# Graph attention and mixture of experts on one core: a quarter of the messages aggregated as high and low parts, expert weights streamed

## The chip, the cores and the metric

The kernel runs on one core of one Trainium2 chip. A core has a matrix engine (TensorE, PE in the profile, with its weight loads as PEld), a vector engine (VectorE, DVE), an engine for activations and copies (ScalarE, ACT), a general engine (GpSimd, POOL) that here also issues the indirect transfers, and SyncE (SP), which issues the other transfers. Each works through its own queue in order; semaphores tie them together. The metric is device time in microseconds (us), lower is better.

## The reference, cut to what matters

```python
def gnn(x, src, dst, W, attn, W_out):          # x layer-normed, (6250, 256)
    h = einsum('ni,hid->nhd', x, W)            # 4 heads of 64
    e = leaky_relu(<h[src], a_src> + <h[dst], a_dst>, 0.2)      # 100000 edges, sorted by dst
    alpha = exp(e - segment_max(e, dst)[dst])
    msg = alpha / segment_sum(alpha, dst)[dst] * h[src]
    return segment_sum(msg, dst).reshape(N, 256) @ W_out
def ffn(t, router_w, w1, b1, w2, b2):          # 8 experts, top 2, all computed for all tokens
    c = combine weights of softmax(t @ router_w.T), top 2, normalised
    for e in range(8):
        t_out += c[:, e] * (gelu(t @ w1[e] + b1[e]) @ w2[e] + b2[e])
x = x + gnn(layernorm(x), ...)
x = x + ffn(layernorm(x), ...)
```

Everything is in float32.

## The kernel before

A first part (up to about 92 us) norms the nodes, writes a row of 260 numbers per node to a table in DRAM (four heads of 64 values and one score) and cuts the sorted edges into tiles of 128 edges, each of which belongs to one block of 125 destination nodes. The second part works in iterations over batches of 16 tiles (BT), 52 batches (NBAT). For batch b:

- GpSimd gathers the 16 tiles' source rows from the table, one indirect transfer a tile, into one of three rings. `gathers(b, q)` issues a quad of four and waits until TensorE has aggregated the same quad of batch b - 3. GpSimd's queue is, for iteration `it`, the four quads of batch `it + 3`; in one iteration of each group of blocks the power instruction of `deviations` stands between two quads (at q = 1 for groups 1 to 11, and for group 0).
- In iteration b - 1 TensorE, VectorE and ScalarE work out the attention weights of batch b (`front`, `inside`, `across`, `whole`, `argument` on VectorE, at tile slots k = 2, 3, 5, 7 and 9; TensorE's `chain` at slots 3, 5, 7 and 9, the last being a transpose of `rho` that also waits for the one-hots of slot 8), and VectorE multiplies the gathered rows by them, a quad at each of the slots 11 to 14 (`message`).
- In iteration b TensorE aggregates tile k at slot k: one product of the tile's one-hot matrix of destinations with its 128x260 messages, added into one of three PSUM banks (`aggregate`). ScalarE then copies a bank to SBUF and clears the next (`evacuate`); the product of tile t waits for the clearing after tile t - 2. `onehot(b, q)` on VectorE makes the one-hots of a quad.
- Beside it runs the second layer for groups of three blocks (`GB`), 17 groups, three iterations (48 slots) each: group p has iterations 7 + 3p to 9 + 3p (`START`, `place`). Hidden layers of expert e + 1 stand at steps 0 and 2 of each six slots, as products of high and low halves: `exact` makes six single-pass products of 376 columns from `w1h`, `w1l`, `xTh`, `xTl` (F32R tensors); output products stand at steps 1, 3 and 4. The same slots prepare the next group (`prepare`): on VectorE the variance stands at slot 21 of 48, the norm at 24, the best two experts at 36 and their differences at 37. `behind(g)` puts all of that six slots later for group 12 on. In iterations 0 to 6 there is no expert, only the preparation of group 0 from iteration 4 on.
- SyncE fetches a batch's indices two iterations ahead (`fetch`), loads and stores rows of x and y, and loads the raw `w1` once; ScalarE rounds it to `w1h` (L1440) and VectorE subtracts (`low_w1`, L1046) in iterations 0 and 1. Both halves of all eight experts stay in SBUF.

The order on each engine is written out by hand: per iteration and slot first `edges`, then the second layer's work, or the other way round at four slots (`FIRST`). In the trace an iteration can be recognised by TensorE's L1110, which opens it; aggregation is L1148, a gather L747.

## Time and profile before

| | |
|---|---|
| median of 3 runs | 1513.32 us (1512.67 to 1517.61) |
| profiled execution | 1516.25 us |
| its span, first to last instruction | 1514.1 us |
| busy: PE, PEld, DVE, ACT, POOL | 1382.1, 1121.5, 1108.4, 986.0, 841.6 us |
| TensorE's granted clock, mean | 0.955 |
| moved by DMA | 174.78 MB, 115 GB/s |

Busy time on PE is the time in which a matmul is under way. The matmuls overlap, so the price of one is read from the starts of successive ones, not from its own duration.

### The profile page before, as it was taken

The numbers are of one execution on the slowest core, as the hardware profiler recorded it, in microseconds if no ns is written. First come the engines' busy times: TensorE is split into PE (matmuls) and PEld (weight loads), VectorE is DVE, ScalarE is ACT, GpSimd is POOL, SyncE is SP. The second block draws the span as 40 slices with busy tenths as digits, with TensorE's granted clock in tenths as the row PEclk, the third lists the DMA queues.
The fourth block names the chain that finished last, engine by engine and source line by source line (L and its number), as shares of the span: only waits on it lengthen the run. The fifth ranks groups of instructions, "written<-read, shape, count | busy, mean of one in ns | idle before, by whom it ended". The sixth has DMA issues, their size and how long they took to land.

```text
span 1514.1 us, 28779 instructions
## 1 busy us (share of the span) xinstructions
PE 1382.1 (91%) x7177; PEld 1121.5 (74%) x7177; DVE 1108.4 (73%) x3057; ACT 986.0 (65%) x2522; POOL 841.6 (56%) x886
## 2 busy tenths in 40 slices
PE   5935775899999999999999999999999999999998
PEld 4723444687888888788878788878787878787887
DVE  6625765778787878787878787878787878777543
ACT  3723664676777777676767676767676767677732
POOL 1347777766666666666666666656565656561000
PEclk9975787899999999999999999999999999999999
DMA  9564654434343444444444444444444343474000
GB/s 223 142 192 121 193 149 118 141 102 125 107 122 111 121 115 120 114 118 117 121 114 119 115 115 119 117 117 112 121 109 129 104 129 100 132 89 66 1 18 18
DMA packets 89816, 174.78 MB, mean 115 GB/s; under 512 B 22471, under 2 KB 56081, under 8 KB 89625
## 3 DMA queue, kind: packets, MB, share of 16 engines
q0 software_dynamic: 40448, 111.89, 29.6%
q1 hardware_dynamic: 48103, 60.78, 13.4%
q8 instruction: 64, 1.05, 0.3%
q14 instruction: 95, 0.78, 0.2%
q10 hardware_dynamic: 1106, 0.27, 0.1%
HBM read 159.26 MB, written 14.43 MB: 115 GB/s over the span
## 4 chain that ended last, share of the span: by engine, by line
PE 68%; issue 7%; DVE 7%; ACT 7%; POOL 3%; ACTq 2%; DMA 0%; DVEq 0%; POOLq 0%
PE agg_ps L1148 23%; PE ob L1223 18%; PE hb L1177 15%; POOL ring L747 3%; PE kbank L1110 3%; PE ob L1259 3%; DVE ring L855 2%; ACT acc L1377 2%; PE ob L1229 2%; ACT agg_ps L1380 1%; ACTq L660 1%; PE kbank L1125 1%; ACT L1391 1%; DVE oh L792 1%; PE kbank L1124 1%
## 5 line engine op out<-in xcount | busy, mean ns | idle before, releaser
L747 POOL DMA_INDIRECT ring<-table,srcE x832 | 809.6, 973 | 475.3 <-PE agg_ps L1148 233.8
L1148 PE MATMUL agg_ps<-ring,oh 128*128 128x260 f32 x1664 | 550.3, 424 | 18.2 <-ACT agg_ps L1380 14.7
L1377 ACT COPY acc<-agg_ps x831 | 307.4, 370 | 178.7 <-PE agg_ps L1148 108.8
L1223 PE MATMUL ob<-w_sb,hT 128*125 128x256 f32 x1600 | 410.3, 381 | 1.7
L1380 ACT COPY agg_ps<-zc 128x260 f32 x832 | 314.7, 378 | 98.6 <-ACT acc L1377 3.2
L1148 PEld LDWEIGHTS agg_ps<-ring,oh 128*128 128x128 f32 x1664 | 290.9, 199 | 79.2 <-issue 41.2
L1223 PEld LDWEIGHTS ob<-w_sb,hT 128*125 128x125 f32 x1600 | 296.8, 188 | 53.8 <-issue 8.6
L855 DVE TENSOR_TENSOR ring<-ring,kbank 128x1024 f32<-128x1024 f32 x208 | 245.0, 1215 | 51.9 <-ACT ring L1399 51.7
L1409 ACT ACTIVATE hT<-hb,b_sb 128x375 f32<-128x375 f32 (+1 forms) x272 | 154.0, 566 | 123.3 <-PE hb L1177 122.0
L992 DVE SCALAR_TENSOR_TENSOR y<-ob,cmb,y 125x256 f32<-125x256 f32 x400 | 189.2, 476 | 45.1 <-PE ob L1223 41.7
L1177 PE MATMUL hb<-xTh,w1l 128*128 128x376 f32 (+1 forms) x544 | 186.3, 424 | 0.0
L792 DVE TENSOR_TENSOR oh<-kbank,relE 128x512 f32<-128x512 f32 x208 | 141.6, 681 | 41.6 <-PE kbank L1110 41.2
L1177 PE MATMUL hb<-xTl,w1h 128*128 128x376 f32 (+1 forms) x544 | 136.5, 332 | 0.0
L1177 PE MATMUL hb<-xTh,w1h 128*128 128x376 f32 (+1 forms) x544 | 135.3, 330 | 0.0
L1177 PEld LDWEIGHTS hb<-xTh,w1l 128*128 128x128 f32 x544 | 102.2, 191 | 15.3
L1177 PEld LDWEIGHTS hb<-xTh,w1h 128*128 128x128 f32 x544 | 97.4, 188 | 0.0
L1177 PEld LDWEIGHTS hb<-xTl,w1h 128*128 128x128 f32 x544 | 97.2, 189 | 0.0
L1110 PEld LDWEIGHTS kbank<-d,OT 128*128 128x128 bf16 x832 | 56.4, 97 | 53.0 <-issue 34.8
L1110 PE MATMUL kbank<-d,OT 128*128 x832 | 65.8, 174 | 27.8 <-DVE oh L792 15.1
L755 POOL TENSOR_TENSOR rstd<-mv,root_ 125x3 f32<-125x3 f32 (+1 forms) x17 | 14.8, 871 | 112.6 <-DVE mv L921 112.4
L1409 ACT ACT_TABLE_LOAD x50 | 64.2, 1283 | 1.3 <-issue 0.4
L486 PE MATMUL bank<-wcat,xnT 128*125 128x264 f32 x200 | 57.0, 410 | 5.0 <-DVEq L325 2.9
(280 smaller groups left out, 1341.4 us busy)
## 6 DMA issues: line engine op xcount, KB each, us to landing
OT<-relb_d SPq DMA_DIRECT2D x52, 512.0 KB
ring<-table,srcE POOLq DMA_INDIRECT x832
y<-in_x_dram SPq DMA_DIRECT2D x50, 125.0 KB
out_dram<-y SPq DMA_DIRECT2D x50, 125.0 KB
table<-hrow SPq DMA_DIRECT2D x25, 227.5 KB
acc<-in_x_dram SPq DMA_DIRECT2D x2, 1568.0 KB
acc<-in_L_ffn_w_dram SPq DMA_DIRECT2D x1, 2048.0 KB, 11.5
w_sb<-in_L_ffn_w_dram SPq DMA_DIRECT2D x1, 2048.0 KB, 12.0
```

What stands on the lines that cost most here:

```text
L486: m = T.matmul(bank[2 + b % 3][0:Q, 0:WIDE], xnT[:, b % 2, k, :], wcat[:, k, :], start=k == 0, stop=k == KC - 1)
L747: pool.indirect_dma_start(out=rings[b % RING][:, k, :], out_offset=None, in_=table[:, :], in_offset=bass.IndirectOffsetOnAxis(ap=srcE[:, t ...
L792: v.tensor_tensor(oh[:, (4 * b + q) % OHQ], iota_ps.unsqueeze(1).to_broadcast([P, 4, P]), relE[:, t0:t0 + 4].unsqueeze(2).to_broadcast([P, ...
L855: v.tensor_tensor(m, m, al.to_broadcast([P, 4, H, DH]), ALU.mult).then_inc(S["msg"], 1)
L992: v.scalar_tensor_tensor(y[0:Q, u, i, :], o[0:Q, 0:D], cmb[0:Q, u, i, e:e + 1], y[0:Q, u, i, :], ALU.mult, ALU.add).then_inc(S["ya"], 1)
L1110: m = T.matmul(D_ps[:, t * 3 * H:(t + 1) * 3 * H], OT[:, t * P:(t + 1) * P], d3[:, bass.ds(block_of[half][j], 3 * H)], start=True, stop=True)
L1148: T.matmul(aggf[:, bass.ds(bank_of[k // 8][k % 8], ROW)], oh[:, (4 * b + q) % OHQ, k % 4, :], rings[b % RING][:, k, :], start=False, stop= ...
L1177: t = T.matmul(out_, a, b_, start=j == 0, stop=j == len(terms) - 1)
L1223: t = T.matmul(o[0:Q, 0:D], hT[:, e % 2, f, cols], w2_sb[:, e, f, :], start=f == 0, stop=f == KC - 1)
L1377: A.copy(accf[:, bass.ds(row_of[h][k % 8], ROW)], aggf[:, bass.ds(closed[h][k % 8], ROW)]).then_inc(S["ev"], 1)
L1380: A.copy(aggf[:, bass.ds(coming[h][k % 8], ROW)], zc[:, 0:1].to_broadcast([P, ROW])).then_inc(S["zr"], 1)
L1409: A.activation(hT[:, e % 2, f, 0:w], hbank[f][:, 0:w], ACT.Gelu, bias=b1_sb[:, e, f:f + 1]).then_inc(S["gl"], 1)
```

## The change

Tiles 12 to 15 of a batch, its last quad, are no longer aggregated as one f32 product each. ScalarE copies the quad's messages (128x1040) into an F32R tensor `high`, at slot 3 of the iteration that aggregates them. GpSimd subtracts that from the messages into a second one, `low`, between the first and the second quad of gathers of its iteration. At slots 12 to 15 TensorE makes two products a tile, of `low` and of `high`, with one-hots that stand in an F32R tensor of their own, `ohr`; the first of them waits for `low`. The first three quads are aggregated as before.

To make room in SBUF, the two halves of `w1` don't stay there. They are split an expert at a time in slots 8 to 22, written to a DRAM tensor `w1_d` by SyncE (512 KB an expert), and loaded again by SyncE for every group and expert (136 loads of 512 KB) into a ring of three, 14 slots ahead of the hidden layer or, by SyncE's wait, once the hidden layer three experts back is done.

```diff
@@ -66,6 +66,7 @@
     tab_d = internal("tab_d", (5, GT), I32)
+    w1_d = internal("w1_d", (NE * P, 2 * KC * D))
@@ -73,7 +74,8 @@
         wout_sb = sb("wout_sb", [P, KC, D])
-        w1h, w1l = (sb(n, [P, NE, KC, D], F32R) for n in ("w1h", "w1l"))
+        RW = 3
+        w1x = sb("w1x", [P, RW, 2, KC, D], F32R)
         w2_sb = sb("w2_sb", [P, NE, KC, D])
@@ -593,7 +595,10 @@
             ring4 = [a[:, :, :].rearrange("p k (h w) -> p k h w", h=H) for a in rings]
-            oh = s2("oh", [P, OHQ, 4, P])
+            SQ = 3
+            oh = s2("oh", [P, SQ, 4, P])
+            ohr = s2("ohr", [P, QUADS - SQ, 4, P], F32R)
+            high, low = (s2(n, [P, QUADS - SQ, 4, ROW], F32R) for n in ("high", "low"))
             OT = s2("OT", [P, BT * P], BF16)
@@ -645,11 +650,13 @@
                 "lk init am zr otc D e eT x1m X CC CBp rho rT arg wm sc al oh msg rs agg ev "
-                "w1c w1l on tt oc pj x1 va sq xk tu uh ul rt lgc dif exr cm ct cc cs b2 yb yd yi h1 gl y2 ya st tops").split()}
+                "w1c w1l on tt oc pj x1 va sq xk tu uh ul rt lgc dif exr cm ct cc cs b2 mh ml yb yd yi h1 gl y2 ya st tops").split()}
             W1AT = 33
             ld_w1, ld_ffn, ld_b2 = sem("ld_w1"), sem("ld_ffn"), sem("ld_b2")
+            w1_st = [sem(f"w1_st{r}") for r in range(RW)]
+            w1_ld = [sem(f"w1_ld{r}") for r in range(RW)]
             fld = [sem(f"fld{r}") for r in range(RING)]
@@ -671,6 +678,11 @@
             behind = lambda g: 6 if g >= 12 else 0
+            HIGH_AT = {3: 3}
+            SPLIT1 = {BT // 2 + 2 * e: e for e in range(NE)}
+            LOAD1 = {BT * START + 6 * n - 20: n for n in range(NE * GROUPS)}
+            assert max(SPLIT1) + 2 < W1AT
@@ -710,6 +722,19 @@
                             sp.dma_start(out[bass.ds(rows_[i], Q), :], y[0:Q, u, i, :]).then_inc(y_st[u], 16)
+                    def store_w1(e):
+                        sp.wait_ge(S["w1l"], e + 1)
+                        sp.dma_start(w1_d[e * P:(e + 1) * P, :], w1x[:, e % RW].rearrange("p s k n -> p (s k n)").bitcast(F32)).then_inc(w1_st[e % RW], 16)
+                    def load_w1(n):
+                        r, e = n % RW, n % NE
+                        if n == 0:
+                            for q in range(RW):
+                                sp.wait_ge(w1_st[q], 16 * len(range(q, NE, RW)))
+                        if n >= RW:
+                            sp.wait_ge(S["h1"], 2 * (n - RW + 1))
+                        sp.dma_start(w1x[:, r].rearrange("p s k n -> p (s k n)").bitcast(F32), w1_d[e * P:(e + 1) * P, :]).then_inc(w1_ld[r], 16)
@@ -731,6 +756,11 @@
                                 load_x(p + 1)
+                        for sl in range(it * BT, (it + 1) * BT):
+                            if sl - 1 in SPLIT1:
+                                store_w1(SPLIT1[sl - 1])
+                            if sl in LOAD1:
+                                load_w1(LOAD1[sl])
                     store_y(GROUPS - 1)
@@ -754,8 +784,15 @@
+                    def low_parts(b, q):
+                        j = q - SQ
+                        pool.wait_ge(S["mh"], (QUADS - SQ) * b + j + 1)
+                        gp.tensor_tensor(low[:, j], rings[b % RING][:, 4 * q:4 * q + 4, :], high[:, j], ALU.subtract).then_inc(S["ml"], 1)
                     for it in range(-RING, LAST):
                         for q in range(QUADS):
+                            if q == 1 and 0 <= it < NBAT:
+                                low_parts(it, 3)
                             p, s0 = place(it)
@@ -789,7 +826,7 @@
                         t0 = b * BT + 4 * q
-                        v.tensor_tensor(oh[:, (4 * b + q) % OHQ], iota_ps.unsqueeze(1).to_broadcast([P, 4, P]),
+                        v.tensor_tensor(oh[:, q] if q < SQ else ohr[:, q - SQ], iota_ps.unsqueeze(1).to_broadcast([P, 4, P]),
                                         relE[:, t0:t0 + 4].unsqueeze(2).to_broadcast([P, 4, P]), ALU.is_equal).then_inc(S["oh"], 1)
@@ -1043,7 +1080,7 @@
                         dve.wait_ge(S["w1c"], e + 1)
-                        v.tensor_tensor(w1l[:, e, :, :], w1raw[:, e, :, :], w1h[:, e, :, :], ALU.subtract).then_inc(S["w1l"], 1)
+                        v.tensor_tensor(w1x[:, e % RW, 1], w1raw[:, e, :, :], w1x[:, e % RW, 0], ALU.subtract).then_inc(S["w1l"], 1)
@@ -1066,8 +1103,8 @@
                     def blocks(it, k):
-                        if it == 1 and k < NE:
-                            low_w1(k)
+                        if it * BT + k in SPLIT1:
+                            low_w1(SPLIT1[it * BT + k])
                         elif it == 2 and k == 5:
@@ -1145,8 +1182,16 @@
                             pe.wait_ge(S["zr"], t - 1)
-                        T.matmul(aggf[:, bass.ds(bank_of[k // 8][k % 8], ROW)], oh[:, (4 * b + q) % OHQ, k % 4, :], rings[b % RING][:, k, :],
-                                 start=False, stop=True, skip_group_check=True).then_inc(S["agg"], 1)
+                        bank_ = aggf[:, bass.ds(bank_of[k // 8][k % 8], ROW)]
+                        if q < SQ:
+                            T.matmul(bank_, oh[:, q, k % 4, :], rings[b % RING][:, k, :],
+                                     start=False, stop=True, skip_group_check=True).then_inc(S["agg"], 1)
+                        else:
+                            j = q - SQ
+                            if k % 4 == 0:
+                                pe.wait_ge(S["ml"], (QUADS - SQ) * b + j + 1)
+                            T.matmul(bank_, ohr[:, j, k % 4, :], low[:, j, k % 4, :], start=False, stop=False, skip_group_check=True)
+                            T.matmul(bank_, ohr[:, j, k % 4, :], high[:, j, k % 4, :], start=False, stop=True, skip_group_check=True).then_inc(S["agg"], 1)
@@ -1181,12 +1226,14 @@
                             pe.wait_ge(S["init"], 4)
-                            pe.wait_ge(S["w1l"], NE)
                             pe.wait_ge(S["ul"], TC(g, len(parts(g)) - 1))
                             pe.wait_ge(S["gl"], HC(g, e, f) - 2)
+                        r = (NE * g + e) % RW
+                        if f == 0:
+                            pe.wait_ge(w1_ld[r], 16 * ((NE * g + e) // RW + 1))
                         fs = slice(f * P, (f + 1) * P)
-                        exact(hbank[f][:, 0:w], [(w1h[:, e, k, fs], w1l[:, e, k, fs]) for k in range(KC)],
+                        exact(hbank[f][:, 0:w], [(w1x[:, r, 0, k, fs], w1x[:, r, 1, k, fs]) for k in range(KC)],
                               [(xTh[:, u, k, 0:w], xTl[:, u, k, 0:w]) for k in range(KC)]).then_inc(S["h1"], 1)
@@ -1387,6 +1434,13 @@
+                    def high_parts(b, q):
+                        j = q - SQ
+                        act.wait_ge(S["msg"], QUADS * b + q + 1)
+                        if b > 0:
+                            act.wait_ge(S["agg"], BT * (b - 1) + 4 * q + 4)
+                        A.copy(high[:, j], rings[b % RING][:, 4 * q:4 * q + 4, :]).then_inc(S["mh"], 1)
                     def table_of_exp():
@@ -1437,7 +1491,9 @@
                         act.wait_ge(ld_w1, 16)
-                        A.copy(w1h[:, e, :, :], w1raw[:, e, :, :]).then_inc(S["w1c"], 1)
+                        if e >= RW:
+                            act.wait_ge(w1_st[e % RW], 16 * (e // RW))
+                        A.copy(w1x[:, e % RW, 0], w1raw[:, e, :, :]).then_inc(S["w1c"], 1)
@@ -1457,10 +1513,14 @@
                                 evacuate(it, k)
-                            if it == 0 and k >= BT - NE:
-                                high_w1(k - BT + NE)
+                            if it * BT + k in SPLIT1:
+                                high_w1(SPLIT1[it * BT + k])
                             elif it == NBAT and k == 0:
                                 evacuate_last()
+                            if k in HIGH_AT:
+                                b = it
+                                if 0 <= b < NBAT:
+                                    high_parts(b, HIGH_AT[k])
                             if k == 9 and it + 1 < NBAT and p is not None:
                             if k == 10 and it + 1 < NBAT:
```

## Rows read from the trace of the kernel before

**Rows 1.** The page's first part: busy us, share of the span, instructions.

```profile
PE 1382.1 (91%) x7177; PEld 1121.5 (74%) x7177; DVE 1108.4 (73%) x3057; ACT 986.0 (65%) x2522; POOL 841.6 (56%) x886
```

**Rows 2.** Windows: length, busy PE, PEld, DVE, ACT, POOL (instructions), clock, DMA.

```profile
900.00:976.00 76.00, 75.03 (x403) 61.98 (x402) 60.79 (x167) 54.38 (x138) 47.44 (x50) 1.00 0.41 117
```

**Rows 3.** Waits from 900 to 1053 us: total us, times, longest.

```profile
POOL ring L747 <- PE agg_ps L1148: 32.0, 22, 2.4
```

**Rows 4.** Timeline of TensorE from 922 us: start, us, what [idle before <- releaser].

```profile
922.28 0.70 PE L1148 MATMUL agg_ps<-ring,oh 128*128 128x260 f32 x2
922.63 0.69 PE L1177 MATMUL hb<-xTh,w1l 128*128 128x376 f32 x2
...
923.51 0.50 PE L1177 MATMUL hb<-xTh,w1h 128*128 128x376 f32 x2
923.85 0.60 PE L1148 MATMUL agg_ps<-ring,oh 128*128 128x260 f32 x2
924.28 1.04 PE L1223 MATMUL ob<-w_sb,hT 128*125 128x256 f32 x4
```

**Rows 5.** Timeline at an iteration's end, VectorE and TensorE.

```profile
853.35 0.69 DVE L792 TENSOR_TENSOR oh<-kbank,relE 128x512 f32<-128x512 f32 x1
...
854.46 0.78 PE L1110 MATMUL kbank<-d,OT 128*128 x8
```

**Rows 6.** Groups by line on GpSimd: busy us, mean ns | idle before.

```profile
L228 POOL TENSOR_SCALAR_AFFINE_SELECT ident<-ident 128x128 f32<-128x128 f32 x1 | 0.3, 288 | 0.2 <-POOL ident L226 0.2
...
L230 POOL MEMSET onesP<- 128x128 f32 x1 | 0.2, 198 | 0.0
```

**Rows 7.** Timeline of GpSimd and TensorE before the full phase.

```profile
92.87 0.95 POOL L747 DMA_INDIRECT ring<-table,srcE  x1 [36.71 <-POOLq L191]
...
145.21 3.83 PE L1148 MATMUL agg_ps<-ring,oh 128*128 128x260 f32 x8
...
157.35 0.95 POOL L747 DMA_INDIRECT ring<-table,srcE  x1 [0.30 <-issue]
...
260.60 0.89 POOL L755 TENSOR_TENSOR rstd<-mv,root_ 125x3 f32<-125x3 f32 x1
...
262.84 1.09 PE L1229 MATMUL ob<-ident,xn 125*128 125x125 f32 x4 [10.57 <-DVE xn L927]
```

**Rows 8.** Timeline of VectorE and GpSimd around one gather.

```profile
919.21 0.96 DVE L898 TENSOR_TENSOR xn<-acc,rden 125x768 f32<-125x768 f32 x1
...
919.55 1.43 POOL L747 DMA_INDIRECT ring<-table,srcE  x1 [0.30 <-issue]
```

**Rows 9.** Timeline of a group's second and third iteration, slots 3 to 9.

```profile
863.33 0.95 POOL L747 DMA_INDIRECT ring<-table,srcE  x1 [0.30 <-issue]
...
864.58 0.15 DVE L915 TENSOR_TENSOR mv<-stat 125x3 f32<-125x3 f32 x1
...
866.02 0.18 DVE L827 TENSOR_TENSOR Xm<-kbank,kmask 64x32 f32<-64x32 f32 x1 [0.47 <-PE kbank L1125]
...
868.00 0.67 DVE L792 TENSOR_TENSOR oh<-kbank,relE 128x512 f32<-128x512 f32 x1
...
869.25 0.28 PE L1128 MATMUL kbank<-ident,rho 64*128 64x64 f32 x1
...
888.50 0.94 POOL L747 DMA_INDIRECT ring<-table,srcE  x1 [0.30 <-issue]
...
890.53 0.18 DVE L953 TENSOR_TENSOR dif<-lg,top 125x24 f32<-125x24 f32 x1
...
892.54 0.68 DVE L792 TENSOR_TENSOR oh<-kbank,relE 128x512 f32<-128x512 f32 x1
...
893.65 0.27 PE L1128 MATMUL kbank<-ident,rho 64*128 64x64 f32 x1
```

**Rows 10.** Groups by line on ScalarE: busy us, mean ns | idle before.

```profile
L1440 ACT CAST w1h<-acc 128x512 fp32r<-128x512 f32 x8 | 4.9, 614 | 0.0
```

**Rows 11.** DMA issues: count, KB each, median us to landing.

```profile
acc<-in_L_ffn_w_dram SPq DMA_DIRECT2D x1, 2048.0 KB, 11.5
```

## Prediction

> **What bounds the kernel now.** I read the page first: TensorE is busy for 91% of the span, more than any other engine [rows 1]. Then the stretches: over three iterations of 16 tiles in the full phase TensorE is busy 75.03 of 76.00 us, VectorE 60.79, ScalarE 54.38 [rows 2]. From iteration 7 to 51, then, what TensorE is spared can be won. GpSimd is not the bound there: its gathers wait 32.0 us for TensorE in two groups of iterations, six in all, 5.3 us in each [rows 3]. I looked last at the timeline of the phase before, iterations 0 to 6, because its span differs: there the gathers run without a pause and TensorE waits.
>
> The change has two effects on an iteration, four cheaper products on TensorE and one long instruction on GpSimd, and I follow each.
>
> **Four cheaper products.** A tile's aggregation is one f32 product of 260 columns in two passes. From its start at 923.85 to the next product is 0.43 us [rows 4]. In its place come two single-pass products of 260 columns. The nearest row is the hidden layer's, also single-pass, of 376 columns: its last two take 0.34 us, 0.17 each [rows 4]. By columns that is 0.12, and a tile costs 0.24; if columns don't count it is 0.34. I take 0.25, as the hidden products follow one another at little over what their columns ask. Entering such a run costs something too: tile and hidden layer together take 1.57 us (922.28 to 923.85), less 0.43 is 1.14, where six at 0.17 make 1.02 [rows 4]. So a tile that stands alone among f32 products saves 0.43 - 0.25 - 0.09 = 0.09, and one next to a hidden layer 0.18. The order by hand puts hidden layers at steps 0 and 2 of six. Of the tiles 12 to 15 that makes four neighbours in a group's first iteration (0.72 us) and two in its second and third (0.54 each).
>
> Not all of it arrives. VectorE's one-hots of tile 15 end at 853.35 + 0.69 = 854.04, and TensorE's next iteration, which waits for them, begins at 854.46 [rows 5]. The row of the one-hots shows no idle time ahead of it: VectorE can't come earlier because TensorE does, so in the first iteration 0.42 us can be used. Three iterations give 0.42 + 0.54 + 0.54 = 1.50, one 0.50, and 45 give **22.5 us**. At 0.34 a tile they give 16, at 0.24 with no cost of entering 30.
>
> **The long instruction on GpSimd: what it costs there.** No row has a subtraction of two SBUF tensors of 1040 columns on GpSimd. Its rows are a select with one input, 288 ns for 128 columns, and a memset with none, 198 [rows 6]; an input costs 90 ns. Two inputs would be 378 ns, or 3.1 us for 1040 columns if nothing of it is a fixed start; the two inputs alone, with the start and the writing free, are 1.5. I take 2.4, between them and near the one-input select scaled by columns (2.34). The Trainium skill (GPSIMD Engine Reference, Performance versus the Vector engine) gives 4497 ns for an f32 add of 2048 columns, an estimate of 2.28 us here; the sum would be some 3 us smaller by it. In the full phase 2.4 us fits into the 5.3 that GpSimd waits.
>
> **The front.** In iterations 0 to 5 it doesn't fit. The low part of iteration b stands in GpSimd's queue behind the first four gathers of batch b+3, and TensorE's tile 12 of batch b now waits for it. Gathers begin at 92.87, one each 1.25 us; the 52nd, the last ahead of the first low part, starts at 157.35 [rows 7]. TensorE has run tiles 9 to 12 of that iteration by 149.04 (145.21 + 3.83) [rows 7]. It will stand until 158.3 + 2.4 = 160.7, and again in each iteration after, since GpSimd then needs 20 + 2.4 us for 16 gathers and a low part. What ends this stretch now is GpSimd's power instruction of the first group, at 260.60 behind the 132nd gather; TensorE's first transposes after it start at 262.84, having waited 10.57 us [rows 7]. Six low parts will stand ahead of it, so it moves by 6 x 2.4 = **14.4 us** (9 to 19 with 1.5 to 3.1), and all behind it moves along. Later GpSimd's slack covers the low part: it ends about tile 9, tile 12 needs it.
>
> **What queues behind it on VectorE.** While VectorE subtracts or multiplies two SBUF tensors, GpSimd is held up: the gather issued at 919.55, 0.34 us into the 0.96 us of such an instruction, takes 1.43 us, and it ends 0.81 after that instruction did, where others take 0.95 in all [rows 8]. The engines thus share something that one holds at a time. I expect the same the other way round: VectorE's instructions with two SBUF inputs will wait for a low part that has begun. By the Trainium skill (SBUF — State Buffer, Who interferes with whom), the pair of ports that GpSimd shares with VectorE is held for a whole instruction, and an instruction of VectorE with two SBUF inputs stands against one of GpSimd that reads SBUF. The trace agrees in the one direction that it has.
>
> So I ask what VectorE does in these 2.4 us. In a group's second iteration the low part would run from 864.28 (863.33 + 0.95) to 866.7. The seven small instructions of the variance begin at 864.58, the first with both inputs in SBUF [rows 9]: 2.1 us late. Of that VectorE had 0.47 to spare ahead of 866.02, so 1.65 are left; its one-hots end at 870.3 in place of 868.67, and TensorE's transpose that needs them, now at 869.25, waits 1.05 us [rows 9]. In the third iteration the low part runs from 889.44 to 891.84 and meets the difference of the logits at 890.53, 1.3 us late; the one-hots end at 894.5, TensorE's transpose at 893.65 waits 0.85 [rows 9]. In the first iteration there is only the maximum behind the scans, a fraction of a microsecond that VectorE has to spare. Variance and differences stand at these steps for groups 1 to 11; from group 12 on they come six steps later, outside the low part. So 11 x (1.05 + 0.85) = **20.9 us** (0 if VectorE doesn't wait; with a low part of 3.1 us each stall is 0.7 longer, 36).
>
> **What I cost at nothing.** ScalarE's high part: a cast of 512 columns takes 614 ns [rows 10], so 1040 take at most 1.25 us, behind tile 3's evacuation; TensorE needs the next evacuation only two tiles on, and ScalarE idles 21.6 of 76 us [rows 2]. Without that cover it would be 52 x 1.25 = 65 us. The weights: 136 loads of 512 KB from SyncE's queue, each issued 14 to 16 tiles ahead of use, of which 48 take 76 us; the load of 2048 KB took 11.5 us [rows 11], so a quarter of it 2.9. In SyncE's queue they stand behind the fetch of an iteration, and a load's wait (for a hidden layer two slots earlier) is over before the next fetch. Uncovered, 2.9 us each would make 394 us. Splitting the weights earlier, with eight stores, falls into the front, where GpSimd sets the pace. The one-hots only change their tile.
>
> **Sum.** 1516.25 (a span of 1514.1 and 2.15 around it) - 22.5 + 14.4 + 20.9 = 1529.0. The median of the runs is 2.9 below the profiled execution's time, so I predict **1526 us**, 0.8% slower. Its own range is 1514 to 1536, from the ends of the terms.
>
> **Rivals.** First, VectorE doesn't wait for GpSimd, since only gathers have been seen to wait: -22.5 + 14.4 gives 1508 in the profile and 1505 in the median, faster. It decides where the stalls fall below 8.1 us, 0.37 in each of the 22 iterations. For it: the small instructions need the shared thing for a moment only, and might slip in. Against it: the gather's 0.48 us. Second, the low part is slower, 3.1 us or more: front 18.6, stalls 36, sum +32, a median of 1545; from about 5 us GpSimd sets the pace of the full phase as well. For it: no row with two inputs. Third, the single-pass products win nothing at this width, because the load of the one-hots ahead of each sets their pace: the 22.5 are gone and the median is 1549. Against it: 0.17 us for 376 columns, load included [rows 4].
>
> **How the numbers follow.** Forecast 0.58, no waiting 0.27, slow low part 0.10, no gain 0.05. A difference of 0.3% (4.5 us) is about what a measurement of this kernel can tell. The forecast's terms may still add up to no change (0.12 of its 0.58) or less (0.04); of the first rival 0.21 are faster, 0.06 the same. So faster 0.25, same 0.18, slower 0.57. The range runs from just below the first rival to a little above the forecast's own, 1502 to 1538; what lies outside are the slow rivals and the tail of the fast one.
>
> **What would show it.** The two new products of a tile start 0.12 apart. The subtraction's row on GpSimd has a mean near 2.4 us. TensorE waits for it at tile 12 in the first iterations, about 12 us in iteration 0, and the transposes of 262.84 come near 277. Three iterations take 0.4 us more than now up to group 11 (1.9 - 1.5) and 1.5 less after. The variance's first instruction and the difference of logits are late or long by 1 to 2 us, and the transpose of 869.25 is released by the one-hots. If VectorE shows no such delay, the first rival holds; if iterations of late groups are no shorter, the third.

## The result, and the profile of the changed kernel

The changed kernel takes **1562.85 us** in the median of 8 runs (1559.48 to 1566.09); the kernel before, in runs beside it, 1515.56 (8 runs, 1511.61 to 1517.61). The ratio is 1.0317, with an interval from 1.0300 to 1.0334: 47 us slower, where the prediction had 1526 and at most 1538. The profiled execution has a span of 1558.8 us.

First the busy line of the changed kernel's page, against [rows 1]:

```profile
PE 1361.9 (87%) x7177; PEld 1105.5 (71%) x7177; DVE 1163.9 (75%) x3057; ACT 1034.5 (66%) x2574; POOL 968.3 (62%) x938
```

TensorE does 20 us less, so the products did get cheaper. VectorE is "busy" for 55 us more although it got no new work in the full phase: instructions that are held count as busy.

**The products.** Timeline of TensorE around one of the new tiles, between a hidden layer and an f32 output product (start, us, what):

```profile
722.46 0.52 PE L1222 MATMUL hb<-xTh,w1x 128*128 128x376 f32 x2
722.82 0.28 PE L1193 MATMUL agg_ps<-low,ohr 128*128 128x260 f32 x1
722.93 0.28 PE L1194 MATMUL agg_ps<-high,ohr 128*128 128x260 f32 x1
723.16 1.13 PE L1270 MATMUL ob<-w_sb,hT 128*125 128x256 f32 x4
```

The two products start 0.11 us apart, and 0.34 us after the first the next work begins, where the f32 tile between the same neighbours had 0.43 [rows 4].

**GpSimd.** The two large groups of GpSimd, by line:

```profile
L777 POOL DMA_INDIRECT ring<-table,srcE x832 | 811.1, 975 | 394.1 <-issue 216.5 <-PE agg_ps L1187 113.8 <-POOLq L193 34.6
L790 POOL TENSOR_TENSOR low<-ring,high 128x1040 fp32r<-128x1040 f32 x52 | 124.9, 2403 | 37.0 <-ACT high L1442 36.1
```

A low part takes 2.403 us; the prediction took 2.4 from [rows 6].

**The front.** Timeline of GpSimd and TensorE before the full phase, against [rows 7]:

```profile
156.73 2.39 POOL L790 TENSOR_TENSOR low<-ring,high 128x1040 fp32r<-128x1040 f32 x1
159.35 0.58 PE L1193 MATMUL agg_ps<-low,ohr 128*128 128x260 f32 x1 [13.38 <-POOL low L790]
...
250.78 0.58 PE L1193 MATMUL agg_ps<-low,ohr 128*128 128x260 f32 x1 [6.03 <-POOL low L790]
...
270.51 2.39 POOL L790 TENSOR_TENSOR low<-ring,high 128x1040 fp32r<-128x1040 f32 x1
...
272.85 0.89 POOL L785 TENSOR_TENSOR rstd<-mv,root_ 125x3 f32<-125x3 f32 x1
...
274.89 0.65 PE L1276 MATMUL ob<-ident,xn 125*128 125x125 f32 x4 [0.23 <-DVE xn L964]
```

TensorE stands 13.4 us for the first low part. The power instruction moved from 260.60 to 272.85 and the transposes from 262.84 to 274.89, 12 us; the instruction that ends batch 7's attention weights, `argument`, starts 14.7 us later than before (297.58 for 282.91). The 2.7 us between the two are no longer GpSimd's queue. In iteration 6 `rho` on VectorE, the maximum of the two second scans with both inputs in SBUF, which takes 0.28 us before, is held beside the next low part (VectorE and GpSimd):

```profile
293.52 3.00 DVE L869 TENSOR_TENSOR rho<-FR 64x128 f32<-64x128 f32 x1
...
293.99 2.38 POOL L790 TENSOR_TENSOR low<-ring,high 128x1040 fp32r<-128x1040 f32 x1
```

**The full phase** is where the forecast broke. I took the distance of one `argument` to the next: three iterations take 2.0 us more than before, and no less in late groups (34.9 us behind at batch 38, 45.2 at batch 51). In a group's second iteration, all engines:

```profile
734.04 0.95 POOL L777 DMA_INDIRECT ring<-table,srcE  x1 [0.30 <-issue]
...
734.35 0.14 DVE L857 COPY EX<-EX 4x1 f32<-4x1 f32 x1
734.42 3.00 DVE L858 TENSOR_SCALAR DG<-ident,tt_ 4x4 f32<-4x4 f32 x1
...
735.00 2.39 POOL L790 TENSOR_TENSOR low<-ring,high 128x1040 fp32r<-128x1040 f32 x1
...
737.46 0.27 DVE L859 TENSOR_SCALAR ohF<-iotaR,masks 4x128 f32<-4x128 f32 x1
...
737.79 0.30 PE L1161 MATMUL kbank<-CC,selT 4*64 4x32 f32 x2 [1.64 <-DVE ohF L859]
...
738.06 0.14 DVE L952 TENSOR_TENSOR mv<-stat 125x3 f32<-125x3 f32 x1
```

`DG` is a multiply of 4x4 numbers, a `tensor_scalar`. In the kernel before it takes 0.21 us, 0.39 after the start of the same gather [rows 9]:

```profile
863.72 0.21 DVE L821 TENSOR_SCALAR DG<-ident,tt_ 4x4 f32<-4x4 f32 x1
```

Here it takes 3.00. It begins 0.58 us before the low part's row and ends 0.03 after it. TensorE waits 1.64 us at step 7 for the one-hot behind it. The variance (L952), where the prediction had the hold, starts only when all is over. From group 12 on the variance is elsewhere, and VectorE is held all the same (VectorE and GpSimd, a second iteration of a late group):

```profile
1205.62 2.72 DVE L854 SCALAR_TENSOR_TENSOR tt_<-EX,masks 4x1 f32<-4x1 f32 x1
...
1205.93 2.39 POOL L790 TENSOR_TENSOR low<-ring,high 128x1040 fp32r<-128x1040 f32 x1
```

In the third iteration it is the difference of the logits, as foreseen; between `topf`, a cast that runs during the low part in its usual 0.15 us, and TensorE's step 9:

```profile
761.86 2.42 POOL L790 TENSOR_TENSOR low<-ring,high 128x1040 fp32r<-128x1040 f32 x1
...
762.74 0.15 DVE L989 CAST topf<-topi 125x6 f32<-125x6 uint32 x1
762.92 1.41 DVE L990 TENSOR_TENSOR dif<-lg,top 125x24 f32<-125x24 f32 x1
...
766.76 0.27 PE L1165 MATMUL kbank<-ident,rho 64*128 64x64 f32 x1 [0.66 <-DVE oh L829]
```

To see which steps lose, I cut each iteration at two instructions of TensorE, the transpose of step 9 and that of step 3 (L1128 and L1118 before), and took means of their distances from batch 9 to batch 38, nine or ten of each kind, in us. "Into second" runs from step 9 of a group's first iteration to step 9 of its second. Six experiments that are told below stand beside the two kernels:

| kernel | into second: 9 to 3, 3 to 9 | into third | into first | sum of three |
|---|---|---|---|---|
| before | 16.36, 10.66 | 14.57, 9.88 | 14.68, 10.29 | 76.4 |
| changed | 16.36, **12.95** | 14.15, 10.61 | 14.12, 10.27 | 78.5 |
| e7, products alone | 16.36, 10.66 | 14.52, 9.88 | 14.65, 10.11 | 76.2 |
| e13, a product more | 16.34, 10.66 | 14.53, 9.88 | 14.85, 9.99 | 76.2 |
| e9a, lighter messages | 15.73, 10.66 | 14.38, 9.87 | 14.67, 9.89 | 75.2 |
| e10a, that and lighter clearing | 15.42, 10.66 | 13.65, 9.88 | 13.98, 9.78 | 73.4 |
| e14a, exponentials first | 16.13, 10.67 | 14.47, 9.89 | 14.68, 10.05 | 75.9 |
| e14b, that and the products | 15.68, 10.67 | 14.44, 9.88 | 14.64, 9.94 | 75.3 |

From step 3 to 9 the changed kernel loses 2.29 us in the second iteration and 0.73 in the third. Of these 3.0 us, 1.0 comes back in the stretches from 9 to 3 into the third and the first; 2.0 stay. And from 9 to 3, where the four cheaper products stand, the stretch "into second" is as long as before, to a hundredth of a microsecond.

TensorE's clock is no cause. From 400 to 1500 us the granted clock is 1.00 before and 0.99 in the changed kernel, nearly all of it the higher of its two levels (1.2 and 2.4 GHz); the mean is lower (0.943 for 0.955) mainly by the front, where TensorE waits.

### The profile page after: what moved, and what is told of

It reads as the page before. It is cut to its first block, busy times and chain, and to the rows that moved or that the text cites. A ratio compares the mean times of both kernels' runs of the same rounds, so it can differ in the third digit from the quotient of the medians.

```text
span 1558.8 us, 29203 instructions
## 1 busy us (share of the span) xinstructions
PE 1361.9 (87%) x7177; PEld 1105.5 (71%) x7177; DVE 1163.9 (75%) x3057; ACT 1034.5 (66%) x2574; POOL 968.3 (62%) x938
## 4 chain that ended last, share of the span: by engine, by line
PE 50%; DVE 16%; issue 11%; POOL 8%; ACT 7%; ACTq 2%; DVEq 0%; POOLq 0%
PE ob L1270 14%; PE agg_ps L1187 12%; PE hb L1222 12%; POOL ring L777 7%; ACT acc L1424 3%; PE kbank L1147 3%; PE ob L1306 2%; DVE DG L858 2%; DVE y L1029 2%; DVE ring L892 2%; ACT agg_ps L1427 1%; PE agg_ps L1193 1%; PE ob L1276 1%; ACTq L667 1%; DVE tt_ L854 1%
## 5 line engine op out<-in xcount | busy, mean ns | idle before, releaser
L1187 PE MATMUL agg_ps<-ring,oh 128*128 128x260 f32 x1248 | 423.7, 434 | 11.0 <-ACT agg_ps L1427 7.5
L1222 PE MATMUL hb<-xTh,w1x 128*128 128x376 f32 (+1 forms) x1088 | 309.2, 365 | 0.0
L1187 PEld LDWEIGHTS agg_ps<-ring,oh 128*128 128x128 f32 x1248 | 217.8, 202 | 49.1 <-issue 16.4
L1222 PEld LDWEIGHTS hb<-xTh,w1x 128*128 128x128 f32 x1088 | 194.5, 190 | 10.9
L790 POOL TENSOR_TENSOR low<-ring,high 128x1040 fp32r<-128x1040 f32 x52 | 124.9, 2403 | 37.0 <-ACT high L1442 36.1
L1222 PE MATMUL hb<-xTl,w1x 128*128 128x376 f32 (+1 forms) x544 | 136.6, 332 | 0.0
L1193 PE MATMUL agg_ps<-low,ohr 128*128 128x260 f32 x208 | 84.6, 408 | 43.1 <-POOL low L790 30.8
L829 DVE TENSOR_TENSOR oh<-kbank,relE 128x512 f32<-128x512 f32 x156 | 105.8, 678 | 0.4
L1222 PEld LDWEIGHTS hb<-xTl,w1x 128*128 128x128 f32 x544 | 97.8, 189 | 0.0
L1193 PEld LDWEIGHTS agg_ps<-low,ohr 128*128 128x128 f32 x208 | 41.2, 198 | 65.9 <-issue 63.5
```

The source lines that it names most:

```text
L829: v.tensor_tensor(oh[:, q] if q < SQ else ohr[:, q - SQ], iota_ps.unsqueeze(1).to_broadcast([P, 4, P]), relE[:, t0:t0 + 4].unsqueeze(2).to ...
L1187: T.matmul(bank_, oh[:, q, k % 4, :], rings[b % RING][:, k, :], start=False, stop=True, skip_group_check=True).then_inc(S["agg"], 1)
L1193: T.matmul(bank_, ohr[:, j, k % 4, :], low[:, j, k % 4, :], start=False, stop=False, skip_group_check=True)
L1222: t = T.matmul(out_, a, b_, start=j == 0, stop=j == len(terms) - 1)
```

## Experiments

Theory after the result: the loss is the front (GpSimd's time) and the hold of VectorE; the products save time that does not arrive. Rivals: the streamed weights cost it; ScalarE's high part costs it; the products save nothing on any path.

**What each part costs: e1, e7, e5.** e1 has the streamed weights, but no high and low parts:

```diff
-                        if q < SQ:
-                            T.matmul(bank_, oh[:, q, k % 4, :], rings...
+                        if q < SQ or b < B0:             # B0 = NBAT
+                            T.matmul(bank_, oh[:, q, k % 4, :] if q < SQ else ohr[:, q - SQ, k % 4, :].bitcast(F32), rings...
```

> All tiles are aggregated in f32 as before, with no high and no low part; the first expert weights still come by DMA for each group, and the split of the weights is early. My theory (front held by GpSimd, VectorE held by the low part, products cheaper) has no term for the weights: within 0.3% of the kernel before, 1511 to 1520 us. Rival: the 136 loads of 512 KB slow the gathers or the hidden layers, and are the cause of the loss: then 10 us or more above the kernel before, up to all of the 47 us.

Measured: 1513.39 us, ratio 0.9988 (0.9973 to 1.0003). 136 loads of 512 KB cost nothing that can be measured.

e7 leaves out GpSimd's instruction; a tile of zeros, written once, stands in for the low part (that edit is not shown):

```diff
-                                pe.wait_ge(S["ml"], (QUADS - SQ) * b + j + 1)
+                                pe.wait_ge(S["mh"], (QUADS - SQ) * b + j + 1)
-                            if q == 1 and 0 <= it < NBAT:
-                                low_parts(it, 3)
```

> GpSimd does no subtraction: the low part is a tile of zeros written once, so the aggregation leaves out the low part's value; both products, the high part and the weight loads are as in the changed kernel. My theory: the gain of the products alone, 16 to 30 us below the kernel before: 1485 to 1499. Rival, that the single-pass products win nothing at 260 columns: 1513 or more. Rival, that the high part on ScalarE or the weight loads cost the time: above 1530.

Measured: 1517.31 us, ratio 1.0019 (1.0007 to 1.0031). My theory missed and its first rival gave the time: the products and the high part alone win nothing. They do relieve TensorE. The same stretch of 1000 us in the kernel before and in e7 (length, busy PE, PEld, DVE, ACT, POOL, clock, DMA):

```profile
280.00:1280.00 1000.00, 979.61 (x5229) 807.21 (x5228) 789.71 (x2154) 712.25 (x1796) 624.66 (x643) 1.00 0.42 117
```

```profile
280.00:1280.00 1000.00, 965.40 (x5236) 795.55 (x5236) 789.92 (x2160) 747.95 (x1836) 623.20 (x643) 0.99 0.57 171
```

14.2 us less busy, and the same length. TensorE's waits in e7 from 350 to 1200 us say what filled part of it (in total, times, longest). Before, the waits for ScalarE's clearing were 6.3 us in all and those of the transposes for VectorE 3.3; now they are 12.6 and 7.3:

```profile
PE agg_ps L1189 <- ACT agg_ps L1423: 8.8, 14, 0.8
PE ob L1272 <- DVE y L1022: 7.3, 10, 0.7
PE agg_ps L1181 <- ACT agg_ps L1423: 3.8, 8, 0.7
```

e5 has f32 aggregation in batches 0 to 6 (B0 = 7 in the edit of e1), so no low part in the front.

> Batches 0 to 6 are aggregated in f32 as before, with no high and low part; from batch 7 on it is the changed kernel. Theory: the front's 14.7 us are gone and nothing else, 1545 to 1551 us. Rival, that GpSimd's low parts in the front are made good later: 1555 or more.

Measured: 1548.37 us, ratio 1.0226 (1.0209 to 1.0243). The low parts of batches 0 to 6 cost 14.5 us, the held `rho` of iteration 6 among it. So the 47 us fall into four differences: weights -1.3 (e1 less its kernel before), products and high part +3.9 (e7 - e1; 0.8 in the profiled executions), the low part in the full phase +31.1 (e5 - e7), the front +14.5. Each is taken from one kernel to the next, so that they add up is no test of them.

**The hold: e4, e3, e6, e11, e12, e2.** e4 puts a memset where the subtraction was, and zeros for the low part:

```diff
-                        gp.tensor_tensor(low[:, j], rings[...][:, 4 * q:4 * q + 4, :], high[:, j], ALU.subtract).then_inc(S["ml"], 1)
+                        gp.memset(spare[:, :], 0.0).then_inc(S["ml"], 1)     # 128x1560
```

> In place of the subtraction GpSimd writes zeros into a spare tile of 1560 columns, about as long (2.4 us by columns from the 198 ns for 128) and with no SBUF input; TensorE waits for it as for the low part, and uses zeros as the low part, so the low part's value is left out. My theory, that an instruction of VectorE stands against one of GpSimd that reads SBUF beside it: only the front's 14 us stay on top of the kernel with the products alone (1517), so 1528 to 1536. Rival, that any long instruction of GpSimd holds VectorE, reading or not: as the changed kernel, 1555 to 1565.

Measured: 1533.70 us, ratio 1.0123 (1.0101 to 1.0146). The time lies in the theory's range, but not by its mechanism. The memset took 1.42 us, not 2.4, so the front paid only 5.6 us (the `argument` of batch 8 against e7's), and VectorE is held (a second iteration; then a third, of another group):

```profile
1030.74 2.00 DVE L859 TENSOR_SCALAR DG<-ident,tt_ 4x4 f32<-4x4 f32 x1
...
1031.30 1.41 POOL L791 MEMSET spare<- 128x1560 f32 x1
```

```profile
747.40 1.43 POOL L791 MEMSET spare<- 128x1560 f32 x1
748.45 0.18 DVE L991 TENSOR_TENSOR dif<-lg,top 125x24 f32<-125x24 f32 x1
```

`DG` again ends with GpSimd's instruction (1032.74 and 1032.71), although that reads nothing. `dif`, with two SBUF inputs, starts in the middle of the memset and takes its usual 0.18, where the subtraction held it for 1.41. So there are two kinds of hold. The Trainium skill (SBUF — State Buffer, Who interferes with whom) states both: two SBUF inputs on VectorE stand against GpSimd's reads alone, and a `tensor_scalar` from SBUF to SBUF can use both pairs of ports and then stands against any use of the shared pair. The rows agree, 2.00 and 0.18. The prediction had used only the first of the two rules.

e3 puts the low part behind eight gathers instead of four (`if q == 2` for `if q == 1`).

> One number is changed: GpSimd's low part stands behind the first eight gathers of its iteration instead of the first four, so it runs two to three us later, behind VectorE's slot 5 and 6. My theory, that the loss comes from which VectorE instructions the low part meets: the front keeps its 14 us, the second iteration of each group loses most of its 2.6 us, in sum 1515 to 1538. Rival, that the low part holds VectorE by as much wherever it stands, or that its mere length on GpSimd delays the gathers and so TensorE: 1555 or more.

Measured: 1554.74 us, ratio 1.0272 (1.0238 to 1.0306); a miss, and the rival's time. The second iteration is down to 10.65 us from step 3 to 9, so the hold is gone, but now the low part is late for tile 12: from 350 to 1200 us TensorE waits 35.6 us for it, 21 times, and the stretch into the first iteration takes 16.30 us for 14.65 in e7. GpSimd's and TensorE's rows of one such wait:

```profile
716.21 1.42 POOL L777 DMA_INDIRECT ring<-table,srcE  x1 [0.30 <-issue]
717.64 2.40 POOL L790 TENSOR_TENSOR low<-ring,high 128x1040 fp32r<-128x1040 f32 x1
```

```profile
720.28 0.38 PE L1193 MATMUL agg_ps<-low,ohr 128*128 128x260 f32 x1 [1.39 <-POOL low L790]
```

Beside this low part VectorE multiplies messages, an SBUF and a PSUM input; 57 such instructions began beside a low part in batches 7 to 51, all at their usual 1.22 us.

e6 keeps the place in GpSimd's queue, has f32 in the front, and waits for VectorE's second scans:

```diff
                     def low_parts(b, q):
+                        if b + 1 < NBAT:
+                            pool.wait_ge(S["rho"], b + 2)
```

> As the kernel whose first seven batches are in f32, and GpSimd's low part also waits until VectorE has finished the second scans of the iteration (its last instruction before step 9), so that it runs beside VectorE's one-hots and its wait for the exponentials. Theory, that the loss depends on which instruction of VectorE the low part meets and whether VectorE has a wait behind it: the second iteration's 2.3 us fall to 0 to 1 us (the normalisation of the first iteration may be held), so 1514 to 1530. Rival, that a low part costs as much wherever it stands: 1540 or more. In neither case under 1510, because the products win nothing.

Measured: 1528.85 us, ratio 1.0088 (1.0061 to 1.0115): 19.5 of the 31 us of the hold are gone, and the second iteration is as long as before (27.03 us). Now the transposed one-hots of step 10 are held, 1.15 us for 0.75, mostly within VectorE's wait for ScalarE:

```profile
900.81 2.39 POOL L793 TENSOR_TENSOR low<-ring,high 128x1040 fp32r<-128x1040 f32 x1 [2.52 <-DVE rho L872]
...
902.60 1.15 DVE L825 TENSOR_SCALAR OT<-OT,pid 128x2048 bf16<-128x2048 bf16 x1
```

Of the rest, 0.9 us a group stand in the stretch into the third iteration (25.31 us, 24.40 in e7). There GpSimd's power instruction stands behind the low part in the queue, so it too waits for the scans, and VectorE's norm waits for it:

```profile
800.42 0.42 DVE L967 TENSOR_SCALAR xn<-y,mv,rstd 125x256 f32<-125x256 f32 x1 [1.25 <-POOL rstd L786]
```

From 350 to 1200 us that is 13.9 us in 11 waits, none of which e7 has.

e11 is e5 with four low parts of 260 columns, e12 is e6 with the same:

```diff
+                        for i in range(4):
+                            t = gp.tensor_tensor(low[:, j, i], rings[b % RING][:, 4 * q + i, :], high[:, j, i], ALU.subtract)
+                        t.then_inc(S["ml"], 1)
```

> As the kernel whose first seven batches are in f32 (1548), but GpSimd's low part is four instructions of 260 columns instead of one of 1040; nothing waits between them. Theory, that the hold lasts for a single instruction of GpSimd and VectorE gets in between two: the diagonal of the second iteration ends some 1.8 us earlier, and the time falls by 15 to 25 us, to 1523 to 1533. Rival, that GpSimd keeps what it holds through a row of instructions without a pause: 1545 to 1552.

> The four short low parts together with the wait for the second scans (1529 with one long low part). Theory: the held one-hots and normalisation get in between, but TensorE's tile 12 in one iteration of three still waits for the low part, so a little less than with the long one, 1520 to 1529. Rival, that the split costs GpSimd its fixed time three more times and makes tile 12 later: above 1531.

Measured: e11 1531.50 us (ratio 1.0100, 1.0068 to 1.0132), e12 1532.76 (1.0104, 1.0074 to 1.0135). e11 wins 17 us over e5 though GpSimd works longer (747 ns each, 2.9 us in all): the hold is for one instruction, and VectorE gets in between. Its `DG`:

```profile
1026.68 0.72 DVE L861 TENSOR_SCALAR DG<-ident,tt_ 4x4 f32<-4x4 f32 x1
1027.43 0.71 DVE L862 TENSOR_SCALAR ohF<-iotaR,masks 4x128 f32<-4x128 f32 x1
```

Where the hold is already out of the way, the split wins nothing: e12's median is 3.9 us above e6's, as its rival had it, though the two intervals overlap.

e2 subtracts on VectorE, at step 6:

```diff
-                        gp.tensor_tensor(low[:, j], ...)      # GpSimd, at q == 1
+                        v.tensor_tensor(low[:, j], ...)       # VectorE, edges(it, 6)
```

> The low part is subtracted by VectorE (slot 6 of an iteration) instead of GpSimd; all else is the changed kernel. My theory: the front's 14.7 us and the hold of VectorE (about 46 us) are gone, what is left is the gain of the products (22 to 30 us) less what 1.3 us more on VectorE costs where it has no slack (0 to 0.4 us per iteration): 1486 to 1512 us, below the kernel before. Rival 1, the products win nothing: 1515 or more. Rival 2, the ScalarE high part or the extra products themselves cost the time: near 1550.

Measured: 1523.65 us, ratio 1.0061 (1.0038 to 1.0084), 39 us below the changed kernel. The instruction takes 1.226 us there. It is above the range, as its first rival had it, because the gain of the products, which the range counted on, is missing.

**Where the products' gain goes: e8, e13, e9, e10, e14.** In e7, between the transposes of step 9 and step 3, the rows of ScalarE, then those of VectorE, read:

```profile
739.52 1.28 ACT L1441 ACT_TABLE_LOAD   x1
...
740.92 0.35 ACT L1420 COPY acc<-agg_ps  x1
741.38 0.38 ACT L1423 COPY agg_ps<-zc 128x260 f32 x1
741.70 0.22 ACT L1448 ACTIVATE kbank<-arg 128x64 f32<-128x64 f32 x1
741.85 0.30 ACT L1449 ACTIVATE ring<-arg 128x64 f32<-128x64 f32 x1
```

```profile
739.60 0.22 DVE L866 TENSOR_TENSOR arg<-eC,kbank 128x64 f32<-128x64 f32 x1 [0.35 <-PE kbank L1159]
...
742.19 2.35 DVE L885 TENSOR_TENSOR ring<-ring,kbank 128x1024 f32<-128x1024 f32 x2 [1.31 <-ACT ring L1449]
...
747.50 0.68 DVE L822 TENSOR_TENSOR oh<-kbank,relE 128x512 f32<-128x512 f32 x1
748.81 0.44 DVE L878 TENSOR_TENSOR agg_ps<-agg_ps,sc 128x260 f32 x1 [0.63 <-ACT agg_ps L1423]
```

That suggests a chain: VectorE's argument, ScalarE's table, evacuation and exponentials, VectorE's messages, one-hots and rescaling, and so to step 3. TensorE's tiles run beside it. e8 removes the product of `low` from e7.

> As the kernel with the products alone, but the product with the low part is left out, so TensorE does one single-pass product for each of the tiles 12 to 15, and the low part's value is missing. Theory now: from the transpose at step 9 to the transpose at step 3 the chain through VectorE and ScalarE sets the time and TensorE has slack there, so less work at tiles 12 to 15 moves nothing: 1510 to 1519. Rival, that TensorE's products still set the time and two of them cost as much as the f32 one: then one saves at least half of 0.43 us for 4 tiles of 52 iterations, 45 us, and the time is near 1475; if two cost 0.24, near 1492.

Measured: 1518.14 us, ratio 1.0021 (1.0005 to 1.0037), as the theory had it. TensorE's busy time falls by another 17 us in the same 1000, and nothing moves:

```profile
280.00:1280.00 1000.00, 948.62 (x5090) 775.54 (x5089) 790.05 (x2159) 749.02 (x1835) 623.59 (x644) 1.00 0.58 171
```

e13 goes the other way, from e1:

```diff
+                            T.matmul(bank_, ohr[:, q - SQ, k % 4, :], low[:, q - SQ, k % 4, :], start=False, stop=False, ...)   # zeros
                             T.matmul(bank_, ... f32 as in e1
```

> The kernel with f32 aggregation and streamed weights (1513), with a single-pass product of zeros of 260 columns put ahead of the f32 product of each of the tiles 12 to 15: some 0.12 us each and 0.09 for the change of kind, 0.5 to 0.8 us more of TensorE in an iteration. Theory, that VectorE's and ScalarE's chain sets the time from step 9 to step 3 and TensorE is close behind it: what TensorE saves is worth nothing, what it loses is worth most of itself, 12 to 35 us more, 1525 to 1548. Rival, that TensorE has slack of its own there as large as what the products spared: under 1519.

Measured: 1513.92 us, ratio 0.9984 (0.9972 to 0.9997): the rival. TensorE isn't even close behind the chain; it takes 208 products more for nothing, at 987.75 busy of 1000 us:

```profile
280.00:1280.00 1000.00, 987.75 (x5376) 822.45 (x5375) 791.21 (x2150) 710.79 (x1789) 620.52 (x641) 0.99 0.56 171
```

e13 also speaks against a gain of the products that only the high part on ScalarE hides: it has no high part, and TensorE still has room there.

The busy share of PE, the number from which the prediction began, doesn't tell whether TensorE has room. The Trainium skill says so too (Perfetto Trace Analysis, Identifying the Most-Contended Engine: matmul busy time is no good measure of how near the limit TensorE is, and the arithmetic rate against its peak and the share of weight loads are to be taken). That share was 74% before.

e9a and e9b shorten VectorE's messages by leaving the fourth head unweighted, e10a and e10b also ScalarE's clearing, to 32 of 260 columns; "a" is on e1, "b" on e7:

```diff
-                        m = ring4[b % RING][:, 4 * q:4 * q + 4, :, 0:DH]
+                        m = ring4[b % RING][:, 4 * q:4 * q + 4, 0:3, 0:DH]          # e9, e10
-                        A.copy(aggf[:, bass.ds(coming[h][k % 8], ROW)], zc[:, 0:1].to_broadcast([P, ROW]))
+                        A.copy(aggf[:, bass.ds(coming[h][k % 8], 32)], zc[:, 0:1].to_broadcast([P, 32]))   # e10
```

> Aggregation in f32 as before, but VectorE multiplies only three of the four heads of the messages (the fourth stays unweighted), which takes some 0.3 us off each of four instructions between steps 9 and 3. Theory (this chain of VectorE sets the time and TensorE is close behind): the time falls by 10 to 30 us and then TensorE's work holds it; 1485 to 1505. Rival, that TensorE alone sets the time: no change, 1510 or more.

> The same lighter messages, with the single-pass products (low part zero, its value left out). Theory: with VectorE's chain out of the way the gain of the products now shows: 12 to 25 us below the kernel with light messages and f32 products, where at full messages the two were within 4 us. Rival, that single-pass products cost TensorE as much as the f32 one: no difference between the two light kernels.

> f32 aggregation as before; VectorE leaves the fourth head of the messages unweighted, and ScalarE clears only 32 of 260 columns of a bank, which takes some 0.15 us off each tile on ScalarE (sums are then not cleared). Theory (the chain through VectorE and ScalarE ran ahead of TensorE by little): 1480 to 1493, TensorE now setting the time. Rival, that ScalarE was no part of the chain: 1493, as with the lighter messages alone.

> The same with the single-pass products (low part zero, its value left out). Theory: with both engines lighter the products' saving on TensorE, 0.36 us per iteration by its busy time, arrives: 10 to 20 us below the kernel with the same two cuts and f32 products. Rival, that the products save no time on any path: within 3 us of it.

Measured: e9a 1493.41 (ratio 0.9857, 0.9834 to 0.9879), e9b 1493.23 (0.9855, 0.9831 to 0.9879), e10a 1471.47 (0.9706, 0.9689 to 0.9722), e10b 1467.43 (0.9687, 0.9671 to 0.9703). Less work on VectorE wins 20 us and less on ScalarE 22 more, with the old products: the time is theirs. (e10a fell below its range of 1480 to 1493.) By the table the stretches differ: the one into the second iteration gives way to lighter messages (15.73 us for 16.36), the one into the first does not (14.67 for 14.68) but does to lighter clearing (13.98). What I expected of the "b" kernels, that TensorE would then be the bound and the products show, didn't come (0.2 us in e9b) or hardly (4.0 in e10b, below the least I gave).

e14 shortens the chain with no work left out. ScalarE's three exponentials go ahead of tile 10's evacuation and clearing: e14a in the kernel before, e14b in e7, e14c in e2.

```diff
+                            if k == 10 and it + 1 < NBAT:
+                                weigh(it + 1)
                             if 0 <= it < NBAT:
                                 evacuate(it, k)
...
-                            if k == 10 and it + 1 < NBAT:
-                                weigh(it + 1)
```

> The kernel before, with one thing moved: ScalarE's three exponentials of a batch stand ahead of the evacuation and clearing of tile 10 instead of behind them. Theory, that the time from the transpose of step 9 to that of step 3 is a chain VectorE argument, ScalarE exponentials, VectorE messages, one-hots, front: the messages begin some 0.7 us earlier in each of 45 iterations, the time falls by 10 to 30 us, to 1485 to 1505, less where ScalarE's later tiles end last. Rival, that TensorE's own work sets these steps: no change.

> The same move in the kernel with the products alone (low part zero, its value left out). Theory: with the chain shorter some of the products' saving arrives: 3 to 12 us below the kernel before with this move. Rival, that other parts of the chain still cover it: within 3 us of it.

> The same move in the changed kernel with the low part on VectorE (1524 without the move), with the whole computation. Theory: it falls by about as much as the kernel before does, to 1495 to 1512, and stays above it by the 6 to 9 us that the low part costs VectorE. Rival, that the low part is hidden once VectorE's messages begin earlier: as the kernel before with the move.

Measured: e14a **1506.10** us (ratio 0.9936, 0.9923 to 0.9950), e14b 1499.33 (0.9893, 0.9878 to 0.9908), e14c **1505.94** (0.9928, 0.9913 to 0.9943). From argument to first message it is now 2.28, 1.80 and 3.07 us in the three kinds of stretch (medians), where it was 2.63, 2.58 and 3.86, and VectorE's wait for the exponentials from 350 to 1200 us (before, then e14a) is

```profile
DVE ring L855 <- ACT ring L1399: 31.6, 32, 1.9
```

```profile
DVE ring L855 <- ACT ring L1399: 12.2, 23, 1.1
```

That confirms the chain, though e14a's 9.4 us are just short of the 10 expected. e14b shows the first real gain of the products: 6.8 us below e14a. e14a and e14c beat both kernels, and are equal, where I had expected e14c 6 to 9 us above. By the medians the products' gain (6.8) and the cost of the subtraction on VectorE (e14c less e14b, 6.6) cancel.

## Why the prediction was wrong

**Four cheaper products, 22.5 us: the step that failed.** TensorE was relieved almost as forecast, by 0.36 us of busy time in an iteration (14.2 us in a stretch of 39) for 0.50, but "what TensorE is spared can be won" did not hold. It was read from a busy share of 75.03 in 76 us. Measured: +3.9 us with the high part, and no loss from one product more. The prediction saw the edge of this, 0.42 us of slack at the boundary in a group's first iteration, and clipped only that one. In truth TensorE sets none of the three stretches from step 9 to step 3: work of VectorE and ScalarE does, and the one into the first iteration was shortened by lighter clearing on ScalarE alone. The term was also loosely summed: its rows give 0.12 us for entering a run of single-pass products (1.14 less 1.02), not 0.09, and 0.34 a tile with that cost is 9 us, not 16. The third rival, that the products win nothing, gave this outcome for another reason: its mechanism, one-hot loads that set the pace, is refuted by TensorE's busy time and by the 0.11 us between the two products.

**VectorE held, 20.9 us: a hold there is, but of other instructions and longer.** Measured: 31.1. Of it the prediction had 11 second iterations at 1.05; they lose 2.3 each from step 3 to 9, and the late groups 1.9, where it had zero. It let the hold begin with the low part's row, expected at 864.28 [rows 9]. `DG`, which in the trace before starts at 863.72, 0.56 us ahead, was counted as safe, and it was `DG` that was held, to the end. Since `tt_` and `DG` stand at these steps in every group, the variance's move from group 12 on spares nothing. Third iterations at 0.85: the difference of the logits was held as foreseen and 0.73 lost, but 1.0 comes back in the stretches from 9 to 3.

**The front, 14.4 us: the mechanism right, the number partly luck.** The low part's 2.403 us for 2.4 was right, and e5 gives 14.5. But GpSimd's queue moved the transposes by 12 us only (274.89, not "near 277"); the other 2.7 are the held `rho` of iteration 6, the maximum behind the scans, which the prediction had at a fraction of a microsecond. **Nothing for the weights: right** (-1.3, within noise). **Nothing for the high part:** right within the 3.9 us of products and high part together; no run separates the two.

By terms: the products put the forecast 26 us too low, the hold 10, the rest under 2; in sum the 37 between 1526 and 1563.

## What to carry to other kernels

Before costing a saving on the engine with the highest busy share, ask whether the stretch in question waits for another engine: put a little dummy work on it, and see whether the time moves. On VectorE, look not only for two SBUF inputs but for any `tensor_scalar` from SBUF to SBUF beside a long GpSimd instruction, list all of VectorE's instructions from half a microsecond before its row to its end, and break the GpSimd instruction into short ones or move it beside work with PSUM inputs. A delay on a chain that other waits follow can be given back in part: here, of 3.0 us lost in a group, 1.0.

## What the runs showed of the hardware that I had not expected

- The hold begins before the row of the instruction that causes it: `DG`, started 0.58 us before the low part's row and 0.38 after the start of the gather ahead of it, was held to the low part's end (3.00 us); in the kernel before, the same instruction at the same distance behind that gather took 0.21. `rho` (3.00) began 0.47 and `tt_` (2.72) 0.31 before the row. Why is open; rows on GpSimd are rough.
- A memset on GpSimd, which reads no SBUF, holds a 4x4 `tensor_scalar` (2.00 us for 0.21) and not a subtraction with two SBUF inputs (0.18). A cast (0.15), a copy of one column (0.14, in e11), and all instructions with a PSUM input ran through low parts at their usual length.
- Four GpSimd instructions of 747 ns in a row let VectorE in between: no `DG` of that kernel took over 0.73 us.
- TensorE at 98.8% busy had room for 208 more products.
